# Leaving out TensorE's products without a reader behind the scans of a four-level vision block

**Profiler page.** One profiled execution on the slowest core, in us unless ns is written; L12 is line 12 of the kernel. 1 busy time (PEld: TensorE's weight loads), 2 busy tenths in 40 slices (PEclk: granted clock), 3 DMA queues, 4 the chain that ended last, 5 costly groups with the idle time before them and its releaser, 6 DMA issues.

```text
span 649.7 us, 7674 instructions; the slowest of 8 cores (642.5 to 649.7 us)
## 1 busy us (share of the span) xinstructions
PE 539.1 (83%) x2653; PEld 285.1 (44%) x2653; DVE 532.7 (82%) x566; ACT 488.5 (75%) x874; POOL 379.4 (58%) x188
## 2 busy tenths in 40 slices
PE   8988777887877987887778777799789799888986
PEld 3544333433342343443335342425479555433463
DVE  3789999999999676999999999975463665889755
ACT  4898969788896389888787879632256856899952
POOL 2799979889987257999997978841253000000000
PEclk9978989878889998898797789896969899989999
DMA  8067777965752005456474474400000040000000
GB/s 237 17 144 162 185 149 161 209 148 141 175 105 65 1 0 114 124 141 154 110 181 102 114 166 94 98 0 1 0 1 1 3 163 1 0 2 1 1 1 9
DMA packets 18326, 56.54 MB, mean 87 GB/s; under 512 B 3272, under 2 KB 5960, under 8 KB 18160
## 3 DMA queue, kind: packets, MB, share of 16 engines
q1 hardware_dynamic: 18288, 56.06, 36.1%
HBM read 45.40 MB, written 1.21 MB: 72 GB/s over the span
## 4 chain that ended last, share of the span: by engine, by line
PE 34%; ACT 30%; DVE 14%; POOL 11%; issue 7%; DMA 4%; SPq 1%; DVEq 0%; POOLq 0%; ACTq 0%
ACT fourth L797 12%; DVE prod L1175 6%; POOL prod L613 5%; PE P_b L1641 4%; PE P_m L1641 4%; ACT P_b L819 3%; DMA soft<-soft 2%; PE P_y L1956 2%; DVE state L1175 2%; POOL fourth L596 2%; POOL nrm L596 2%; ACT P_m L819 2%; ACT delta L1048 2%; PE P_b L1595 2%; PE P_y L1904 2%
## 5 line engine op out<-in xcount | busy, mean ns | idle before, releaser
L797 ACT ACTIVATE fourth<-padded,b_turned 128x128 f32<-128x128 f32 x464 | 142.9, 388 | 12.9 <-PE P_b L1641 12.7
L613 POOL TENSOR_TENSOR prod<-prod,spare 128x1024 f32<-128x1024 f32 x44 | 103.1, 2364 | 12.3 <-DVE prod L1175 12.2
L1641 PE MATMUL P_m<-shared_weights,fourth 128*128 128x128 f32 x256 | 46.2, 339 | 56.6 <-ACT fourth L797 56.6
L1175 DVE TENSOR_TENSOR_SCAN prod<-spare,P_m 128x1024 f32<-128x1024 f32 x32 | 73.0, 2280 | 7.2 <-ACT spare L819 4.1
L1175 DVE TENSOR_TENSOR_SCAN state<-P_m,fourth 128x1024 f32<-128x1024 f32 x32 | 72.6, 2269 | 4.4 <-issue 3.1
L1525 PE MATMUL P_y<-state,shared_weights 128*64 128x512 f32 x256 | 70.3, 672 | 6.1 <-DVE state L1185 5.6
L1175 DVE TENSOR_TENSOR_SCAN state<-P_b,nrm 128x1024 f32<-128x1024 f32 x32 | 72.6, 2269 | 2.3 <-issue 2.3
L1641 PEld LDWEIGHTS P_m<-shared_weights,fourth 128*128 128x128 f32 x256 | 36.7, 173 | 84.4 <-ACT fourth L797 80.2
L1175 DVE TENSOR_TENSOR_SCAN prod<-spare,P_b 128x1024 f32<-128x1024 f32 x32 | 72.3, 2260 | 0.4 <-PE P_b L1641 0.3
L1185 DVE TENSOR_TENSOR state<-state,P_c 128x1024 f32<-128x1024 f32 x60 | 69.8, 1203 | 0.0
L1525 PE MATMUL P_y<-prod,shared_weights 128*64 128x512 f32 x256 | 61.0, 597 | 0.0
(11 more groups left out here) (368 smaller groups left out, 1082.5 us busy)
## 6 DMA issues: line engine op xcount, KB each, us to landing
spare<-bc_store SPq DMA_DIRECT2D x88, 256.0 KB, 4.6
fourth<-bc_store SPq DMA_DIRECT2D x44, 256.0 KB, 4.8
soft<-soft SPq DMA_DIRECT2D x18, 256.0 KB, 5.8
shared_weights<-in_shared_w SPq DMA_DIRECT2D x15, 239.5 KB, 6.4
lqhk<-delta SPq DMA_DIRECT2D x12, 256.0 KB, 5.8
delta<-gate_store SPq DMA_DIRECT2D x4, 512.0 KB, 6.8
delta<-delta SPq DMA_DIRECT2D x6, 256.0 KB, 6.7
delta<-in_pick_w SPq DMA_DIRECT2D x1, 1024.0 KB, 10.3
```

What stands on the lines that cost most here:

```text
L613: last = nc.gpsimd.tensor_tensor(place(pair, dh), place(pair, dh), slots[load % 3], ALU.mult)
L797: last = nc.scalar.activation(to, du, ACT.Identity, scale=b_turned[:, kk // 2, n:n + 1])
L1175: nc.vector.tensor_tensor_scan(place(pair, dh)[:, back], decay[:, back], drive[:, back], 0.0, ALU.mult, ALU.add).then_inc(scanned.sem, 1)
L1641: last = nc.tensor.transpose((P_m, P_b)[dh][:, b * 128:b * 128 + 128], turned_drive[:, dh, b * 128:b * 128 + 128], sw("ident"))
```

**Timings so far.**

| what | before |
| --- | --- |
| time, median of 3 | 650.18 us (650.01 to 651.64) |
| the profiled execution's own time | 651.58 us |
| its span on the slowest core | 649.7 us |
| TensorE busy | 539.1 us (83%), 2653 matmuls |
| ScalarE busy | 488.5 us (75%) |
| VectorE busy | 532.7 us (82%) |
| granted clock, mean, cores of the two dies | 0.918 and 0.928 |

**Task.**

```python
x = _L0_conv_ref(x, ...)                       # two layers: conv, selective scan, gate
x = x + _L1_conv_ref(_gn(x), ...)              # group norm, involution 3x3
t = _to_tokens(x)                              # 1024 tokens of 64
t = t + _L2_attn_ref(_ln_t(t), ...)            # softmax(l h^T) g
t = t + _L2_ffn_ref(_ln_t(t), ...)             # 8 experts, top 2, gelu
t = t + _L3_attn_ref(_ln_t(t), ...)            # see below
t = t + _L3_ffn_ref(_ln_t(t), ...)             # 16 lattices, top 6

def _L3_attn_ref(values, Wq, Wv, Vw):
    feat = jnp.tanh(query[:, :, None, :] + value[:, None, :, :])
    score = jnp.einsum('biju,u->bij', feat, Vw)
    ...                                        # causal mask, softmax over keys
    return jnp.matmul(attn, values)

def _L3_ffn_ref(x, ...):
    logits = jnp.einsum('bsd,ed->bse', x, gate_w)
    top_logits, indices = jax.lax.top_k(logits, TOP_K)
    scores = jax.nn.softmax(top_logits, axis=-1)
    ...                                        # weighted lattices, out_w, residual, layer norm
```

**Change tried.** All calls of `keep_warm` are dropped, with the helper itself and `top_wait_pe`, which did nothing but wait and call it. No other instruction is changed.

```diff
-            def keep_warm(n, P=P_y):
-                for _ in range(n):
-                    nc.tensor.matmul(P[:, HALF:HALF + 256], sw("center128"), SW[:, 0:256], start=True, stop=True)
...
-            def norm_pe(f, src, ready, first, step=1, turn=0, warm=0, bank=P_y):
-                keep_warm(warm, bank)
+            def norm_pe(f, src, ready, first, step=1, turn=0):
...
                     nc.tensor.matmul(P_b[:, f.banks[h]], sw("mean2"), sq[:, part],
                                      start=True, stop=True).then_inc(f.var.sem, 1)
-                keep_warm(2)
...
-            def top_wait_pe(f, steps=range(2, TOP_STEPS - 3, 3)):
-                for j in steps:
-                    pe.wait_ge(f.dve.sem, f.dve.at(f.turn, j))
-                    keep_warm(1)
...
             nc.tensor.matmul(P_m[:, 0:HALF], sw("b_reduce"), ones, start=True, stop=False)
-            keep_warm(1)
...
-            keep_warm(2)
             pe.wait_ge(group_dve.sem, FRAMED)
...
-            keep_warm(2)
             top_pe(top_expert, n_ffn, normed, E2, "Wr")
...
             keys(0)
-            keep_warm(1)
...
                     last.then_inc(pair_mm.sem, 1)
-                    if b + 1 < QB:
-                        keep_warm(1, P_m)
...
-            norm_pe(n_lat, X_mine[:], add_out, 1, 0, warm=1)
+            norm_pe(n_lat, X_mine[:], add_out, 1, 0)
             pe.wait_ge(n_lat.out.sem, n_lat.out.at(n_lat.turn))
             top_pe(top_lat, n_lat, normed_mine, E3, "gate")
-            keep_warm(4)
-            top_wait_pe(top_lat)
             top_turn_pe(top_lat)
```

**Outcome.** The kernel now needs 0.59% more time.

The changed kernel takes 654.77 us (median of 4 runs) against 650.1 us; the ratio is 1.0059, with a 95% interval of 1.0038 to 1.0080. One run of the changed kernel, in which one die had a clock of 0.82 to 0.84, is left out of the ratio.

A forecast was written before the change was run, and what follows sets the result against it. Behind the scans a chain of waits bounds the kernel, passing between ScalarE, TensorE and VectorE. Clock losses of 5 us less 2.9 us saved give about +2 us: 652.2 us, 648.5 to 656 us in 8 of 10 cases.

The forecast's parts named there:

- the lattice stage at half clock: Choice of the lattices and mixing: TensorE idle for nearly 5 us without the products, lower clock behind it, costing about 3 us.
- the clock come back after some 4 us of work: Mixing of the lattices: by the pace of other stretches, full clock was expected again after some 4 us of work.
- 2 us saved in the pair attention: Pair attention: five pieces of 0.63 us in the chain, 2 us of their 3.15 counted as saved, ScalarE being close behind.
- 1 us of them lost to the clock: Pair attention: with 0.7 us less per step, idle gaps become common and cost 1 us where TensorE sets the end.
- The term ahead of the pair attention: Between the norm and the keys: idle gaps lower the clock, costing as much again, 1 us.
- the products ahead of the involution: Ahead of the involution: 1.92 us of products in the chain, 0.5 us counted as saved, since the normalised image waits behind.
- the 0.4 us of two further pieces: Two pieces in the chain, ahead of the pair attention and of the lattice norm, counted as 0.4 us saved together.
- A term put at nothing: Experts: the prediction's sum holds no gain or loss for this stage.
- some 7 us of idle time in the preparation of the attention's operands: Preparation of the attention's operands: TensorE said to lie idle for some 7 us, with a granted clock of 0.65.

**Why the prediction was right in its direction, and where it missed.**

The change leaves out 47 TensorE products without a reader. The prediction said 652.2 us, 2 us slower, and slower as the likeliest case; it measured 654.8 us, 3.8 us slower.

**The main cause: the lattice stage at half clock, and it was sized well.** The prediction said that TensorE would lie idle during the choice of the lattices, come out of it at the lower clock, and cost about 3 us. In the trace after, TensorE is idle there for 4.69 us, its granted clock is 0.50 (1.2 GHz of 2.4) behind it, and the stage went from 19.66 to 22.64 us, median of the cores: the logits 0.4 us, the step ahead of the mixing 0.6, the mixing 1.6 (4.87 to 6.50), its last part 0.3. With the eleven products of this stage put back in the changed kernel, the stage took 19.66 us on all cores and the time fell to 652.4 us; with these eleven alone taken out of the kernel before, the time rose by 3.6 us. With only the four put back that are spread through the choice, the mixing had its 4.87 us again. That these products give the mixing its clock is thereby shown. The Trainium skill, "TensorE: Matmul & The Clock Gate", section "HAM oscillation — how this bites in real kernels", tells of a kernel whose bursts of matmuls start at the lower clock again after each wait; the trace agrees in that the work behind the idle time starts at the lower clock, with 1.06 us for four mixing matmuls there and 1.03 us for eight at the end.

**Two parts of that picture were off, so it is in part luck that the size came out.** The clock did not fall in the choice on most cores: on six of eight it had fallen in a wait of 1.50 us ahead of the logits, which is where the 0.4 us of the logits comes from, and the idle time of the choice came on top. And the prediction let the clock come back after some 4 us of work, while here it stood at 0.50 for 5.8 to 7.1 us of TensorE's work behind the choice, through most of the mixing.

**The step that failed: 2 us saved in the pair attention, 1 us of them lost to the clock.** The prediction counted products that stood in the chain of waits near the end of the pair attention, 0.63 us each, as mostly saved. The changed kernel saved 1.0 us there on four cores, which had a clock of 1.00 near its end (73.2 to 72.2 us), and lost 0.4 to 1.0 us on the four others (73.6 to 74.2 us). So where the prediction had 1 us left over as a gain, the median core kept 0.3 us and the slowest core lost 1.0. The saving was overrated because VectorE's adds of the next block were right behind: in the changed kernel they stand in the chain where the products stood. The loss was underrated because it falls on the turning of the scores (transposes ahead of the weighted sum), on which VectorE waits. With the pair products alone taken out, that turning ran at a clock of 0.50 and took 3.73 instead of 1.78 us in the chain, the stretch 74.9 to 75.6 us, and the kernel was 2.9 us slower. The products there, taken alone, paid for themselves.

**The term ahead of the pair attention, 1 us between the norm and the keys, was right for most cores.** Six of eight went from 5.4 to 6.3 or 6.4 us, behind an idle time of 1.69 us; two kept the clock and went to 5.0. With these three products alone taken out, only three cores paid and the time did not move (650.62 us, ratio 0.9994). So as a price of these products by themselves the term does not stand: with the pair products gone too, a core paid there or in the pair attention.

**The small gains came, or were taken back nearby.** Of the products ahead of the involution 0.5 us was counted; the median core gained 0.9 us. But the mean of the eight cores went from 17.4 to 17.6 us: with these products in place some cores take 14.9 us there, at a clock of 0.89 to 1.00 (12 of 40 core records in five kernels), and without them none of 24, in three kernels, took under 17.4 us or had a clock over 0.71. As the slowest core sets the time, this did not show in it. Of the 0.4 us of two further pieces, the one ahead of the pair attention came only on the two cores that kept the clock; the one ahead of the lattice norm stood in front of VectorE's context add, on which TensorE now waits 0.51 us.

**A term put at nothing: the experts lost 0.6 us.** On every core the granted clock of their first 10 us fell from 0.83 to 0.66, with the two products ahead of the choice of the experts gone; no run put those back alone. The prediction also read some 7 us of idle time in the preparation of the attention's operands; the 13.0 us of that stretch hold 9.44 us of TensorE's work, so 3.6 us were idle. No term of its sum hangs on that, and the clock there was 0.65 before and 0.69 after.

The sum by stages is -0.9, -0.1, +0.6, +1.0, -0.3 and +3.0 us, 3.3 us in all, where the median core lost 2.9 us behind the scans: medians of the parts need not add up to the median of the whole. The slowest core lost 3.5 us, since it is one of those that paid in the pair attention too; 1.6 us of the 3.8 were still there with the lattice products back. That they are those of the keys and the pair attention is read from the slowest core of that trace (80.0 against 78.6 us from the norm to the end of the pair attention), not shown: no run put back those products alone, and the experts' 0.6 us are in that trace too.

What stays open: why, with the products of the pair attention left out, one core keeps its clock through a gap in which another loses it. It goes with what came before: with the three products ahead of the pair attention left out, alone or with those of the pair attention, the clock fell ahead of the keys on just the five cores of sixteen whose involution had taken 14.9 us. No run varied that.

**What to carry to other kernels.**

A product without a reader is judged by the wait that it fills. Here such products earned most in a long idle stretch of TensorE right ahead of a chain of its own work: four in a wait of 4.7 us gave the mixing its full clock. A piece that stands in the chain of waits isn't saved in full when it goes; look at which engine is ready right behind it, and at which clock the next work runs. Take such products out stage by stage, each alone, before adding up: here leaving out the eleven of one stage cost 3.6 us, the twenty-four of another 2.9, and all forty-seven together 3.8.

**What the runs showed of the hardware that was not expected.**

The same idle time gives different clocks on different cores of one run. With the products of the pair attention and the three ahead of it left out, all cores waited 1.69 us ahead of the keys; on core 1 the four query matmuls then took 1.91 us and on core 7 1.08. With its products in place the pair attention took 73.18 us within 0.02 us on all 24 core records of three kernels; without them, in five kernels, it took 72.2, 73.6, 74.2, 74.9 or 75.6 us and nothing between, by where the clock fell. The Trainium skill, "TensorE: Matmul & The Clock Gate", section "Part 1: The HAM clock gate", says that the number of slow matmuls differs from run to run of the same kernel; these cores show the like side by side.

With the pair products alone left out, all eight cores waited 1.98 us near the end of the third block, and behind it the turning of the scores took 3.77 to 3.79 us, where core 3 of the kernel before took 1.95. The clock also rose again behind products that ran at half clock: with the four of the choice put back in the changed kernel, the slowest core's clock was 0.50 in the choice, 0.81 in the step behind it and 1.00 in the mixing; without them it was 0.50 through the 7.5 us behind the choice.
